# The end of a graph-attention kernel: idle matmuls in the last batch's chain, statistics of ten blocks on ScalarE, other shares of the layer norm, a later rise

**Profiler page.** One profiled execution on the slowest core, in us unless ns is written; L12 is line 12 of the kernel. 1 busy time (PEld: TensorE's weight loads), 2 busy tenths in 40 slices (PEclk: granted clock), 3 DMA queues, 4 the chain that ended last, 5 costly groups with the idle time before them and its releaser, 6 DMA issues.

```text
span 712.9 us, 13034 instructions
## 1 busy us (share of the span) xinstructions
PE 554.8 (78%) x2823; PEld 400.6 (56%) x2823; DVE 513.0 (72%) x1450; ACT 350.6 (49%) x1177; POOL 412.3 (58%) x465
## 2 busy tenths in 40 slices
PE   8989999994477777878887678787777778778560
PEld 6989999992245544545555455454544555545340
DVE  5956232112469888878899877888889898798885
ACT  5544445544035464535655536454554555645432
POOL 0000100004777777777777777777777777777892
PEclk9999999997559999999999999999999999999895
DMA  7168869965757675667666776676766677654113
GB/s 209 33 261 327 314 244 333 350 237 168 190 144 191 189 198 156 191 189 193 186 164 197 194 190 183 163 196 187 199 174 173 190 194 198 186 160 118 25 50 132
DMA packets 76259, 134.97 MB, mean 189 GB/s; under 512 B 43752, under 2 KB 50957, under 8 KB 73010
## 3 DMA queue, kind: packets, MB, share of 16 engines
q1 hardware_dynamic: 56052, 76.94, 33.5%
q0 software_dynamic: 19168, 55.52, 29.7%
q10 hardware_dynamic: 960, 1.67, 0.7%
HBM read 100.97 MB, written 33.11 MB: 188 GB/s over the span
## 4 chain that ended last, share of the span: by engine, by line
POOL 31%; issue 25%; PE 20%; DMA 11%; DVE 8%; POOLq 2%; ACT 1%; DVEq 0%; ACTq 0%; SPq 0%
POOL G L550 31%; PE psH L615 13%; DMA G<-table,idx 8%; PE psE L615 4%; PE psH L772 3%; POOLq L546 2%; DVE prod L1004 1%; DVE M L1346 1%; DVE wsc L1015 1%; DMA Wf<-in_WT 1%; DMA attn_b<-in_attn_dst 1%; DVE st L1390 1%; DVE accW L1365 1%; PE psE L740 0%; DVE ohT L1263 0%
## 5 line engine op out<-in xcount | busy, mean ns | idle before, releaser
L550 POOL DMA_INDIRECT G<-table,idx x392 | 374.2, 954 | 203.4 <-issue 112.1
L772 PE MATMUL psH<-M,onehot 128*128 128x264 f32 x880 | 254.9, 419 | 69.0 <-DVE M L1346 67.2
L772 PEld LDWEIGHTS psH<-M,onehot 128*128 128x128 f32 x880 | 164.2, 201 | 119.8 <-issue 54.6
L887 ACT ACTIVATE apart<-iota_f,negslot 128x128 f32<-128x128 f32 x440 | 151.9, 393 | 6.7 <-DMA table<-hbuf 3.0
L1346 DVE TENSOR_TENSOR M<-G,psH 128x528 f32<-128x528 f32 x220 | 151.5, 696 | 0.8 <-PE psH L763 0.8
L1365 DVE TENSOR_TENSOR accW<-psH,accW 128x264 f32 x220 | 94.6, 430 | 33.0 <-PE psH L772 24.3
L895 ACT ACTIVATE onehot<-apart 128x256 f32<-128x256 f32 x220 | 88.1, 401 | 5.0 <-PE psH L772 5.0
L927 ACT COPY ssx<-G 128x16 f32 x220 | 29.8, 204 | 106.6 <-POOLq L541 90.0
L724 PE MATMUL psX<-ohT,sdw 128*64 128x256 bf16 x660 | 62.2, 295 | 15.4 <-DMA sdw<-sdst_d 11.3
L615 PE MATMUL psH<-WSl,xh 128*128 128x448 f32 x192 | 70.8, 369 | 0.3 <-DVE WSl L992 0.2
L615 PE MATMUL psH<-WSh,xh 128*128 128x448 f32 x192 | 70.7, 368 | 0.1
(11 more groups left out here) (189 smaller groups left out, 594.2 us busy)
## 6 DMA issues: line engine op xcount, KB each, us to landing
table<-hbuf SPq DMA_DIRECT2D x22, 1088.0 KB, 5.6
drow<-dst_d SPq DMA_DIRECT2D x22, 640.0 KB, 5.9
sdw<-sdst_d SPq DMA_DIRECT2D x220, 48.0 KB
typ<-typ_d SPq DMA_DIRECT2D x44, 160.0 KB, 5.8
G<-table,idx POOLq DMA_INDIRECT x392
msk<-mask_d SPq DMA_DIRECT2D x22, 160.0 KB
xres<-in_x SPq DMA_DIRECT2D x6, 512.0 KB
xf<-in_xT SPq DMA_DIRECT2D x4, 640.0 KB, 7.1
```

Source lines behind the costliest of these rows:

```text
L550: nc.gpsimd.indirect_dma_start(G[:, g % RING, t, :], None, table, bass.IndirectOffsetOnAxis(ap=idx[:, g, t:t + 1], axis=0)).then_inc(gath[ ...
L772: mm = nc.tensor.matmul(psP[s % 2][:, 0:ROW], onehot[:, s % HOTS, t, :], M[:, s % MSGS, t, :], start=t == 0, stop=t == T - 1)
L887: a_ = nc.scalar.activation(apart[:, s % 2, t, :], iota_f[:, :], ACT.Abs, bias=negslot[:, s, t:t + 1])
```

**Starting point.**

| what | us |
|---|---|
| median of 3 runs | 716.09 |
| lowest, highest | 715.17, 716.17 |
| profiled execution | 714.49 |
| its span | 712.9 |
| busy: PE, DVE, ACT, POOL | 554.8, 513.0, 350.6, 412.3 |
| mean granted TensorE clock | 0.929 of full speed |

**Computes.**

```python
def _layernorm(x, axis=-1, eps=1e-05):
    m = jnp.mean(x, axis=axis, keepdims=True)
    v = jnp.var(x, axis=axis, keepdims=True)
    return (x - m) / jnp.sqrt(v + eps)
...
        # N=3125 nodes, 50000 edges sorted by dst, r=8 edge types, h=8 heads, d=32
        h_all = jnp.einsum('nf,rof->rno', x, W).reshape(r, n, h, d)
        src, dst = (edge_index[0], edge_index[1])
        h_src = h_all[edge_type, src]
        h_dst = h_all[edge_type, dst]
        scores = jnp.einsum('ehd,hd->eh', h_src, attn_src) + jnp.einsum('ehd,hd->eh', h_dst, attn_dst)
        scores = jnp.where(scores > 0, scores, NEG_SLOPE * scores)
        amax = jnp.maximum(jax.ops.segment_max(scores, dst, num_segments=n), 0.0)
        w = jnp.exp(scores - amax[dst])
        denom = jax.ops.segment_sum(w, dst, num_segments=n) + 1e-12
        w = w / denom[dst]
        msg = h_src * w[..., None]
        out = jax.ops.segment_sum(msg, dst, num_segments=n)
        return out.reshape(n, h * d)
...
    x = _layernorm(x + _L0_gnn_ref(x, L0_gnn_W, L0_gnn_attn_src, L0_gnn_attn_dst, edge_index, edge_type_8), axis=-1)
```

**Modification.** Between the last batch's open maxima and its weights, TensorE does five matmuls on constants (`keep_clock`), whose result nobody reads. `rising` (the three operations of the rise) is taken out of `carries` and stands behind it, in the last batch behind `shifted`; the last batch's `alpha` lies in PSUM. ScalarE takes sums and squares of blocks 0 to 9 (`act_statistics`) in three parts, the first ahead of the last batch's weights, and VectorE's statistics of those ten are dropped; it starts with block 10 at step 2 of the batch. GpSimd divides and adds two blocks ahead of its wait for the last gathers, does `roots` for blocks 0 to 17 in place of 0 to 14, and scales blocks 13 to 17 in place of 19 and 20. Blocks 18 to 24 get their root from ScalarE's Sqrt, a reciprocal and one Newton step, in place of an integer start and three Newton steps. ScalarE scales 0 to 12 and 18 to 21, VectorE 22 to 24; ScalarE's last four go out in two stores.

```diff
--- before.py
+++ after.py
@@ -59,12 +59,13 @@
 OP, OT, OE, OG = 125, 4, 500, 100
 
 PARTS = [(0, 5), (5, 5), (10, 5), (15, 3), (18, 3), (21, 2), (23, 2)]
-FINAL = 15
-OUTS = [(0, 5), (5, 5), (10, 5)]
-BY_ACT, BY_POOL, BY_DVE = (15, 4), (19, 2), (21, 4)
-CHAIN, LATE = 6, 8
-MAGIC = 0x5F3759DF
-NEWTON = 3
+FINAL = 18
+OUTS = [(0, 6), (6, 7), (13, 5)]
+BY_ACT, BY_DVE = (18, 4), (22, 3)
+ACT_STATS = 10
+CLOCK = 5
+ACT_PARTS = [(0, 3), (3, 6), (6, 10)]
+CHAIN, LATE, SOON = 6, 8, 2
 assert LANES * 2 == GROUPS and NB * B == STEPS and FULL == LANES - 1 and OP * OT == OE and OE * OG == E
 
 
@@ -123,6 +124,8 @@
         sel8 = sb("sel8", [BH, H])
         sel8T = sb("sel8T", [H, BH])
         maskS = sb("maskS", [BH, B])
+        neghalf = sb("neghalf", [P, FINAL])
+        epsc = sb("epsc", [P, 1])
         win = sb("win", [P, STEPS])
         win128 = sb("win128", [P, STEPS])
         node = sb("node", [P, STEPS])
@@ -228,9 +231,9 @@
         st = sb("st", [P, WINDOWS, 6])
         mv = sb("mv", [P, WINDOWS, 2])
         vare = sb("vare", [P, WINDOWS])
+        part = sb("part", [P, ACT_STATS])
         nmean = sb("nmean", [P, FINAL])
-        neghalf = sb("neghalf", [P, FINAL])
-        half = sb("half", [P, WINDOWS], I32)
+        dev = sb("dev", [P, WINDOWS])
         newt = sb("newt", [P, WINDOWS])
         rstd = sb("rstd", [P, WINDOWS])
         shift = sb("shift", [P, WINDOWS])
@@ -250,6 +253,7 @@
         psAB = psC[0:H, 0:2 * B].rearrange("p (s k) -> p s k", k=2)
         psLR = psC[0:BH, 32:32 + 2 * B].rearrange("p (k s) -> p k s", k=2)
         psAl = psC[:, 64:64 + H]
+        alpha_of = lambda b: alpha[:, :] if b < NB - 1 else psC[:, 80:80 + H]
         pair = lambda q: psD[q % 2][:, 0:GE]
 
 
@@ -288,9 +292,8 @@
         msg_made, p_mm, merged = sem("msg_made"), sem("p_mm"), sem("merged")
 
         rd_made, y_made, ysum_made, stats_made = sem("rd_made"), sem("y_made"), sem("ysum_made"), sem("stats_made")
-        mv_made, root_steps, shift_made, o_st = sem("mv_made"), sem("root_steps"), sem("shift_made"), sem("o_st")
-        neghalf_set, var_made, pow_made, dev_made = sem("neghalf_set"), sem("var_made"), sem("pow_made"), sem("dev_made")
-        last_y, last_ysum = sem("last_y"), sem("last_ysum")
+        mv_made, sqrt_made, root_steps, shift_made, o_st = sem("mv_made"), sem("sqrt_made"), sem("root_steps"), sem("shift_made"), sem("o_st")
+        part_made, y_dve, pow_steps, dev_made = sem("part_made"), sem("y_dve"), sem("pow_steps"), sem("dev_made")
         o_act, o_pool, o_dve = sem("o_act"), sem("o_pool"), sem("o_dve")
 
         block = ctx.enter_context(nc.Block())
@@ -453,15 +456,15 @@
             def store_out(w0, n):
                 sp.dma_start(out[w0 * P:(w0 + n) * P, :].rearrange("(w p) f -> p w f", p=P), xres[:, w0:w0 + n, :]).then_inc(o_st, 16)
 
-            for w0, n in OUTS:
+            for w0, n in OUTS[0:2]:
                 sp.wait_ge(o_act, w0 + n)
                 store_out(w0, n)
+            sp.wait_ge(o_pool, OUTS[2][1])
+            store_out(*OUTS[2])
             sp.wait_ge(o_dve, BY_DVE[1])
             store_out(BY_DVE[0], BY_DVE[1] - 1)
             for lo, hi in ((0, TAIL_SPRAY), (TAIL_SPRAY, TAIL)):
                 sp.dma_start(out[(WINDOWS - 1) * P + lo:(WINDOWS - 1) * P + hi, :], xres[lo:hi, WINDOWS - 1, :]).then_inc(o_st, 16)
-            sp.wait_ge(o_pool, BY_POOL[1])
-            store_out(*BY_POOL)
             sp.wait_ge(o_st, 16 * (len(OUTS) + 5))
 
 
@@ -521,6 +524,8 @@
             pool.nop(nofuse=True).then_inc(edges_ok, 1)
 
 
+            nc.gpsimd.memset(neghalf[:, :], -0.5).then_inc(consts, 1)
+            nc.gpsimd.memset(epsc[:, :], LN_EPS).then_inc(consts, 1)
             pool.wait_ge(rec_out, 16)
             pool.wait_ge(gcol_made, 1)
             pool.nop(nofuse=True)
@@ -551,13 +556,11 @@
                                                  bass.IndirectOffsetOnAxis(ap=idx[:, g, t:t + 1], axis=0)).then_inc(gath[g % FLIGHT], 16)
                 if g >= BEHIND:
                     arrived(g - BEHIND)
-            for g in range(GROUPS - BEHIND, GROUPS):
-                arrived(g)
-
-
-            def normalise(c):
+
+            def normalise(c, lo=0, hi=WINDOWS):
 
                 w0, n = PARTS[c]
+                w0, n = w0 + lo, min(n, hi) - lo
                 pool.wait_ge(rd_made, c + 1)
                 for w in range(w0, w0 + n):
                     a = accW[:, w, :, 0:D]
@@ -571,27 +574,32 @@
 
                 w0, n = OUTS[c]
                 ws = slice(w0, w0 + n)
-                pool.wait_ge(mv_made, w0 + n)
-                nc.gpsimd.tensor_scalar(vare[:, ws], mv[:, ws, 1], 1.0, LN_EPS, ALU.mult, ALU.add).then_inc(var_made, 1)
-                nc.gpsimd.tensor_scalar(nmean[:, ws], mv[:, ws, 0], -1.0, 0.0, ALU.mult, ALU.add).then_inc(var_made, 1)
-                pool.wait_ge(var_made, 2 * c + 2)
-                nc.gpsimd.tensor_tensor(rstd[:, ws], vare[:, ws], neghalf[:, ws], ALU.pow).then_inc(pow_made, 1)
-                pool.wait_ge(pow_made, c + 1)
+                if w0 < ACT_STATS:
+                    pool.wait_ge(part_made, 2 * min(w0 + n, ACT_STATS) + c + 2)
+                if w0 + n > ACT_STATS:
+                    pool.wait_ge(mv_made, w0 + n - ACT_STATS)
+                nc.gpsimd.tensor_scalar(vare[:, ws], mv[:, ws, 1], 1.0, LN_EPS, ALU.mult, ALU.add).then_inc(pow_steps, 1)
+                nc.gpsimd.tensor_scalar(nmean[:, ws], mv[:, ws, 0], -1.0, 0.0, ALU.mult, ALU.add).then_inc(pow_steps, 1)
+                pool.wait_ge(pow_steps, 3 * c + 2)
+                nc.gpsimd.tensor_tensor(rstd[:, ws], vare[:, ws], neghalf[:, ws], ALU.pow).then_inc(pow_steps, 1)
+                pool.wait_ge(pow_steps, 3 * c + 3)
                 nc.gpsimd.tensor_tensor(shift[:, ws], nmean[:, ws], rstd[:, ws], ALU.mult).then_inc(dev_made, 1)
 
-            nc.gpsimd.memset(neghalf[:, :], -0.5).then_inc(neghalf_set, 1)
-            pool.wait_ge(neghalf_set, 1)
-            normalise(0)
+            normalise(0, 0, SOON)
+            for g in range(GROUPS - BEHIND, GROUPS):
+                arrived(g)
+            pool.wait_ge(consts, 6)
+            normalise(0, SOON, PARTS[0][1])
             normalise(1)
+            normalise(2)
             roots(0)
-            normalise(2)
             normalise(3)
             roots(1)
             normalise(4)
             normalise(5)
             roots(2)
-            pool.wait_ge(shift_made, 1)
-            for w in range(BY_POOL[0], BY_POOL[0] + BY_POOL[1]):
+            pool.wait_ge(dev_made, len(OUTS))
+            for w in range(OUTS[2][0], OUTS[2][0] + OUTS[2][1]):
                 nc.gpsimd.tensor_scalar(xres[:, w, :], xres[:, w, :], rstd[:, w:w + 1], shift[:, w:w + 1], ALU.mult, ALU.add).then_inc(o_pool, 1)
 
 
@@ -754,6 +762,11 @@
                 pe.wait_ge(crossS_made, b + 1)
                 pe.wait_ge(bump_made, 2 * b + 2)
                 nc.tensor.matmul(psAl, ohB[:, :], riseD[:, :], start=True, stop=True).then_inc(al_mm, 1)
+
+            def keep_clock():
+
+                for _ in range(CLOCK):
+                    nc.tensor.matmul(psX[0][96:128, 0:STEPS], ident[:, 0:32], win[:, :], start=True, stop=True)
 
             def turn_weights(b):
                 pe.wait_ge(w_made, b + 1)
@@ -796,6 +809,7 @@
                         if i == 0:
                             if b == NB:
                                 spread_open(b - 1)
+                                keep_clock()
                             turn_weights(b - 1)
                             spread_rise(b - 1)
                         sums((b - 1) * B + i)
@@ -904,7 +918,7 @@
                 act.wait_ge(al_mm, b + 1)
                 if b >= 1:
                     act.wait_ge(acc_scaled, b)
-                nc.scalar.activation(alpha[:, :], psAl, ACT.Exp, scale=-1.0).then_inc(al_made, 1)
+                nc.scalar.activation(alpha_of(b), psAl, ACT.Exp, scale=-1.0).then_inc(al_made, 1)
 
             def weights(b):
                 act.wait_ge(dif_made, b + 1)
@@ -926,6 +940,20 @@
                     slot = nc.scalar.snap(s_regs[i], min_val=0, max_val=RING - 1)
                     c_ = nc.scalar.copy(ssx[:, :, i * H:(i + 1) * H], G[:, ds(slot, 1), :, ROW:TROW].rearrange("p a t c -> p (a t) c"))
                 c_.then_inc(ssx_made, 1)
+
+            def act_statistics(c):
+
+                w0, w1 = ACT_PARTS[c]
+                act.wait_ge(ysum_made, w1)
+                act.wait_ge(z_mm, NB)
+                for w in range(w0, w1):
+                    if w:
+                        act.wait_ge(part_made, 2 * w + c)
+                    nc.scalar.activation(msd[:, 0, :], xres[:, w, :], ACT.Identity, scale=1.0 / (16 * F), accum_out=part[:, w:w + 1]).then_inc(part_made, 1)
+                    act.wait_ge(part_made, 2 * w + c + 1)
+                    nc.scalar.activation(msd[:, 1, :], xres[:, w, :], ACT.Square, bias=part[:, w:w + 1], scale=-1.0 / 16, accum_out=mv[:, w, 1:2]).then_inc(part_made, 1)
```

(94 more changed lines are left out.)

**After the run.** The kernel now needs 0.63% less time.

| | us |
|---|---|
| changed kernel, median of 5 runs | 711.85 (711.51 to 713.21) |
| kernel before, 5 runs on the same chip | 716.17 (715.17 to 717.75) |
| ratio, with its 95% interval | 0.9937 (0.9919 to 0.9955) |
| profiled execution and its span | 711.58, 709.9 |

The change made the kernel faster by 4.3 us, inside the predicted range. The two profiled spans differ by 3.0 us only (712.9 and 709.9); the profiled execution of the kernel before took 714.49 us, less than any of its timed runs, so the profiles account for 3.0 of the 4.3 us. What follows compares a stretch that does not depend on when the last gather came in: from VectorE's first running maximum of the last batch to the end of the span. In the kernel before that scan began at 666.01 us (46.9 us to the end), in the changed one at 665.97 (43.9 us).

A forecast was written before the change was run, and what follows sets the result against it. No engine alone sets the pace in the last 40 us; GpSimd allows less than VectorE's some 3 us. The shift ends 3.4 us earlier, stores cancel (0.5 against 0.5), sum 3.4 us: 712.7 us, range 710.6 to 715.0.

The forecast's parts named there:

- the clock: Last batch's 4.1 us gap: idle matmuls should hold the clock up, which fell to 0.50; 1.2 us more.
- GpSimd's last sum: Ended at 696.93; with two blocks done ahead, would end at 694.6, or near 696.3 if roots wait for ScalarE.
- the stores: At the end: three more blocks cost 0.5 us, GpSimd's store no longer issued last gives 0.5 back.
- not 3.4: End of the shift, after GpSimd's last sum: about 700.3 in place of 703.65, 3.4 us earlier.
- The first message 1.6 us earlier: Early last batch: 1.66 us of VectorE statistics go to ScalarE, the rise leaves the chain; first message some 1.6 us earlier.
- the 3 us I had put down: VectorE in the last batch: with earlier messages and the held clock, VectorE alone would be some 3 us early.
- a microsecond of waiting: GpSimd's queue before its last sum: roots may wait for ScalarE's partial sums, expected about a microsecond.
- Statistics of seven blocks and the root chain: Behind GpSimd's last sum: seven blocks of statistics take 3.0 us, the shortened root chain 1.6 us in place of 2.7.

**Why the prediction was right, and where its steps were wrong.**

The forecast was 712.7 us (3.4 us faster); the kernel took 711.85 in place of 716.17, a ratio of 0.9937 (0.9919 to 0.9955). The total held; three of the steps to it did not (the clock, GpSimd's last sum, the stores), and it came out by luck in part: the shift came 1.65 us earlier and not 3.4, and the stores, put down as no gain, gave 1.35.

**The main cause.** The gain comes mainly from the new ending: a shorter chain for the last roots, other shares of the last scaling, and earlier stores. It gives 2.3 of the 3.0 us between the profiles, and only where GpSimd's queue does not wait for statistics. Times from the last batch's first running maximum (the scan), in us; the shift is VectorE's last small result of the layer norm, behind which the last blocks are scaled and stored:

| kernel | VectorE's last merge | GpSimd's last sum | end of the shift | end | ends last |
|---|---|---|---|---|---|
| before | 29.0 | 30.9 | 37.6 | 46.9 | VectorE |
| changed | 27.0 | 31.1 | 36.0 | 43.9 | GpSimd |
| changed, no idle matmuls | 27.1 | 31.1 | 36.2 | 43.8 | GpSimd |
| changed, ten blocks' statistics on VectorE | 29.1 | 34.1 | 39.2 | 46.8 | GpSimd |
| new ending alone | 29.3 | 34.3 | 39.4 | 47.1 | GpSimd |
| changed, no head start for GpSimd | 29.6 | 33.3 | 38.4 | 46.1 | GpSimd |
| statistics on VectorE, GpSimd's roots of blocks 6 to 12 behind its last sum | 29.2 | 28.9 | 37.0 | 44.6 | VectorE |

In the kernel before VectorE ended last: from its last merge it worked 8.65 us without a pause to the end of the shift, and GpSimd's last sum was ready 2.2 us before it was wanted. The last row shows what the new ending gives without ScalarE's statistics: VectorE ends last again, its last merge comes no earlier, and the stretch from the scan to the end is 2.3 us shorter, 0.67 up to the shift and 1.67 behind it; the kernel took 711.97 us, ratio 0.9951 (0.9921 to 0.9981). But the ending also puts larger roots (seven blocks, up to block 12) in front of GpSimd's last divisions, and these roots wait for statistics. With the statistics on VectorE GpSimd stood there 3.33 us, VectorE then waited for GpSimd, and the kernel took 714.93 us, ratio 1.0008 (0.9999 to 1.0018): no gain left. So ScalarE's statistics pay mostly because they come early enough for GpSimd's queue. Between the last row and the changed kernel 0.6 us are left in the profiles, and the timed ratios (0.9951 and 0.9937) do not tell the two apart. Both together, ScalarE's statistics and these roots behind the last sum, were not tried.

In the changed kernel VectorE's last merge came 2.0 us earlier and its own work behind it took 1.4 us less, which would bring the shift 3.4 us forward; GpSimd's last sum, no earlier than before, made it wait 1.78 us, and 1.65 are left.

**The first message 1.6 us earlier: right.** It started 2.0 us earlier (674.66 in place of 676.66 us).

**Idle matmuls hold the clock, 1.2 us: wrong.** The granted clock fell to 0.50 all the same, for about 3.4 us from 675.1 us on. Without the five matmuls the sums of the first three steps took the same 4.53 us, and the kernel took 711.61 us, ratio 0.9952 (0.9936 to 0.9969), where the changed one has 0.9937 (0.9919 to 0.9955). In the kernel before the clock was low from about 673.5 to 680.3 us, twice as long; why it was shorter here even without the matmuls is not shown. The slow clock still cost about as much as before: three steps took 4.53 us where three at full clock take 3.4 (an estimate from 1.13 us a step). So VectorE's last merge came 2.0 us earlier, all of it from the earlier message, and not the 3 us I had put down.

**GpSimd's last sum 0.6 to 2.3 us earlier, and the shift with it: wrong, in where it counted from and in the size.** I counted the shift from this sum, but in the kernel before VectorE did not wait for it (it ended at 696.93 and was taken up at 699.14), so by that trace there was nothing to gain in moving it forward alone. In the changed kernel it is what ends last, as I had said. I had its head start (2.4 us, which it got) less a microsecond of waiting, and it ended at 697.04 in place of 696.93. The head start went into a wait of 0.41 us for VectorE's reciprocals, one of 0.84 us for ScalarE's sums, some 0.5 us for roots of six and seven blocks in place of five, and 0.9 us in its last two divisions, which took 1.05 us each in place of 0.60 while VectorE's wide operations ran. The last term was missing from the sum; with VectorE's operations moved away the two took 1.19 us together. Taking it away brought nothing in all, 711.17 us and 0.9944 (0.9926 to 0.9962), as VectorE's 1.6 us then stood on the path. The head start is needed all the same: without it the kernel took 713.18 us, ratio 0.9965 (0.9935 to 0.9995), 2.2 us more in the profile, because three small operations of VectorE ahead of the first message then took 3.74 us beside GpSimd's sums, and 1.50 with it (the timed intervals overlap).

**Statistics of seven blocks and the root chain: nearly right.** The statistics took 3.1 us against 3.0, the root chain 1.8 us against 1.6 (2.7 before). The shift ended at 702.01 us, 1.65 us earlier.

**The stores, forecast as no gain: wrong, and it made the total come out.** I had 0.5 us of cost for more blocks at the end and 0.5 back for the order of the stores. From the end of the shift to the end of the span it was 9.25 us before and 7.9 us after: 1.35 us. About half is VectorE's smaller share, a term that my sum lacked: it scales three blocks in place of four (1.06 us in place of 1.80), and SyncE issues their stores 1.54 us after the shift in place of 2.28 (at 703.55; 705.93 before). The store of GpSimd's blocks, which was issued last at 707.05 us, now goes ahead of these, but SyncE's last issues take as long as they did (2.05 us in place of 2.17). ScalarE's first store goes out 1.16 us after the shift in place of 2.14, now with two blocks in place of four. SyncE's last issue ends 3.6 us after the shift in place of 4.45. The other 0.5 us lie behind it (4.3 us to the end in place of 4.8), and no run tried the order or the sizes by themselves. 1.65 and 1.35 make the 3.0 us between the two profiled spans.

**What to carry to other kernels.**

Find out first which engine ends last, in the kernel before as well as in the plan: a sum that is ready 2.2 us before it is wanted gains nothing by coming earlier. Then measure two distances, to the last output of the queue that ends last and from there to the end. A part of a change that shortens the second is lost when it puts a wait into the first, so ask of each group of blocks when its last input comes, not how much work it holds. GpSimd's queue runs in order and passed its 3.33 us of waiting on to its last sum, which came 3.0 us later; small work that needs late inputs (here the roots) belongs behind the work that others wait for.

**What the runs showed of the hardware.**

VectorE and GpSimd held each other up where both read from SBUF. An operation of VectorE with two SBUF inputs of 8 values took 0.20, 1.15 or 3.40 us in three kernels that differ elsewhere (the changed one, the one without idle matmuls, the one without GpSimd's head start), and the longest ended within 0.01 us of a row of five GpSimd sums (3.23 us); GpSimd's divisions took 0.60 us alone and 1.05 us beside two wide VectorE operations, which themselves took 0.93 and 0.99 in place of 0.66 and, before, 0.69. VectorE's messages and merges, which read one input from PSUM, kept about 0.70 and 0.43 us. The Trainium skill, "SBUF — State Buffer", section "SBUF: two separate sides", has a port pair that these two engines share as "an exclusive lock, not a bandwidth split", taken by VectorE operations with two SBUF inputs. By that the traces agree on who is held up (3.40 against 0.20 us). They add that a small operation can be held for a whole row: once VectorE did not get in between five GpSimd operations. But in the changed kernel the same operation took 0.20 us in the middle of such a row (671.17 to 674.40 us): it started at 672.93 and ended at 673.13, just as the sum then running did, and the next two took 0.77 and 0.66 us in place of 0.27 and 0.21; what decides between the two is not shown.

The granted clock does not follow the last gap alone: TensorE stood idle 3.3 us in the kernel without idle matmuls (671.4 to 674.7 us), the clock stayed at 1.00 through that gap and fell to 0.50 at about 676.0, 1.3 us after it had begun to work again. With the idle matmuls its longest gap was 1.34 us (until 674.00), and the clock fell at about 675.1.
